# Packed loop bounds and a second block of scatters in flight, in a two-layer attention and mixture-of-experts kernel

**Profile.** One profiled execution on the slowest core, in us unless ns is written; L12 is line 12 of the kernel. 1 busy time (PEld: TensorE's weight loads), 2 busy tenths in 40 slices (PEclk: granted clock), 3 DMA queues, 4 the chain that ended last, 5 costly groups with the idle time before them and its releaser, 6 DMA issues.

```text
span 801.9 us, 16615 instructions
## 1 busy us (share of the span) xinstructions
PE 667.6 (83%) x4689; PEld 611.6 (76%) x4690; DVE 469.8 (59%) x1355; ACT 424.2 (53%) x1003; POOL 331.6 (41%) x459
## 2 busy tenths in 40 slices
PE   4889876798788988807777799996999999969994
PEld 3677765686677877705566799996999999969994
DVE  1475957533666666636776556763575656645662
ACT  3355533234555555506754564644676567656762
POOL 2123266672445564621333200783263536433533
PEclk9999987799999999967888999998999999989998
DMA  6600021444655455563320300357362625562422
GB/s 179 232 27 14 27 76 70 175 147 137 223 186 188 140 189 180 155 219 105 106 65 13 114 26 14 114 190 235 92 154 42 165 40 143 106 206 40 107 48 26
DMA packets 66819, 94.62 MB, mean 118 GB/s; under 512 B 7399, under 2 KB 57181, under 8 KB 66525
## 3 DMA queue, kind: packets, MB, share of 16 engines
q0 software_dynamic: 17312, 42.87, 19.2%
q1 hardware_dynamic: 40221, 42.37, 17.2%
q10 hardware_dynamic: 9248, 8.92, 3.6%
HBM read 60.60 MB, written 33.54 MB: 117 GB/s over the span
## 4 chain that ended last, share of the span: by engine, by line
PE 46%; POOL 13%; DMA 11%; issue 10%; DVE 9%; ACT 5%; SPq 3%; DVEq 1%; ACTq 1%; POOLq 0%
PE YY L908 14%; PE bank L898 12%; POOL xr L534 10%; DMA XG<-xr 4%; PE YY L669 4%; PE YY L835 4%; PE bank L669 4%; PE bank L827 3%; DMA yt<-Y,IDX 2%; PE bank L662 2%; PE bank L655 2%; DMA CTXS<-in_ctx 2%; DMA W1S<-in_L_ffn_ew 1%; DMA MI<-in_mask_Bx1xS_ik 1%; PE bank L844 1%
## 5 line engine op out<-in xcount | busy, mean ns | idle before, releaser
L1228 ACT ACTIVATE hH<-bank,BCOL 128x256 fp32r<-128x256 f32 x216 | 109.8, 508 | 80.1 <-PE bank L898 67.3
L495 POOL TENSOR_TENSOR rest<-mhalf 128x1 f32<-128x1 f32 x120 | 47.7, 399 | 197.4 <-DVE Y L1818 117.6
L1739 DVE TENSOR_TENSOR hL<-hF,hH 128x256 fp32r<-128x256 f32 x216 | 89.6, 425 | 57.6 <-ACT hF L1228 56.2
L534 POOL DMA_INDIRECT xr<-XNR,POSI x80 | 84.3, 1054 | 79.8 <-DVE POSI L1508 56.0
L1228 ACT ACTIVATE hF<-bank,BCOL 128x256 f32<-128x256 f32 x216 | 110.9, 513 | 0.0
L898 PE MATMUL bank<-xgH,even_w1h 128*128 128x256 f32 x288 | 81.0, 290 | 11.0 <-ACT hF L1228 8.4
L898 PE MATMUL bank<-xgH,even_w1l 128*128 128x256 f32 x288 | 78.9, 283 | 0.0
L599 POOL DMA_INDIRECT out_x<-Y,IDX x38 | 70.9, 1867 | 13.0 <-DVE Y L1818 8.4
L908 PE MATMUL YY<-even_w2h,hH 128*128 128x256 f32 x288 | 75.1, 285 | 0.0
L898 PE MATMUL bank<-xgL,even_w1h 128*128 128x256 f32 x288 | 72.1, 284 | 3.0 <-DVE xgL L1871 3.0
L908 PE MATMUL YY<-even_w2l,hH 128*128 128x256 f32 x288 | 74.3, 282 | 0.0
(11 more groups left out here) (258 smaller groups left out, 1882.2 us busy)
## 6 DMA issues: line engine op xcount, KB each, us to landing
XG<-xr SPq DMA_DIRECT2D x66, 136.0 KB
W1S<-in_L_ffn_ew POOLq DMA_DIRECT2D x8, 1024.0 KB, 8.7
W2S<-in_L_ffn_ew POOLq DMA_DIRECT2D x8, 1024.0 KB, 6.7
xr<-PAD SPq DMA_DIRECT2D x23, 272.0 KB
G<-yt SPq DMA_DIRECT2D x24, 256.0 KB, 3.5
XG<-xr SPq DMA_DIRECT2D x20, 272.0 KB, 2.8
CTXS<-in_ctx SPq DMA_DIRECT2D x16, 256.0 KB, 2.7
W1S<-in_L_ffn_eW ACTq DMA_DIRECT2D x13, 256.0 KB, 2.7
```

What stands on the lines that cost most here:

```text
L495: return pool.tensor_tensor(rest[:, cell:cell + 1], mhalf[:, 0:1], mhalf[:, 0:1], ALU.add)
L534: pool.indirect_dma_start(out=(xr0, xr1)[m.n], out_offset=bass.IndirectOffsetOnAxis(ap=POSI[:, k, t:t + 1], axis=0), in_=XNR[:, t, :], in_ ...
L1228: return act.activation(dst, pH[hc % m.hidden][:, 0:BLK], ACT.Relu, bias=cols(L + "sb1", q * m.HC + hc))
L1739: dve.tensor_tensor(hL[:, hc, :], hF[:, hc % m.hidden, :], hH[:, hc, :].bitcast(F32), ALU.subtract).then_inc(f["hL"], 1)
```

**Timings so far.**

- median of 3 runs: 801.14 us (800.15 to 804.48)
- profiled execution: 803.49 us, span 801.9 us
- TensorE busy: 667.6 us, 83% of the span
- VectorE, ScalarE busy: 469.8 us (59%), 424.2 us (53%)
- GpSimd busy: 331.6 us, 41%
- chain that ended last, by engine: PE 46%, POOL 13%, DMA 11%, issue 10%, DVE 9%

**Computes.**

```python
# mixture 1: E = 15 experts, hidden width 256, top 3
probs = softmax(xt @ router_W + router_b)
top_p, top_i = top_k(probs, 3)
h = relu(einsum('nd,edh->neh', xt, eW1) + eb1)
ye = einsum('neh,ehd->ned', h, eW2) + eb2
y = shared + einsum('ned,ne->nd', ye, cw)          # cw: top_p at the chosen experts, 0 elsewhere

# mixture 2: E = 8 experts, hidden width 1024, top 2
probs = sigmoid(flat @ router_w.T)
scores, idx = top_k(probs, 2)
h = relu(einsum('td,edh->teh', flat, ew1) + eb1)
eo = einsum('teh,eho->teo', h, ew2) + eb2
y = shared + einsum('teo,te->to', eo, comb)

x = x + tanh(g_xattn[0]) * attention0(layernorm(x), ctx)
x = x + tanh(g_ffn[0]) * mixture1(layernorm(x))
x = x + tanh(g_xattn[1]) * attention1(layernorm(x), ctx)
x = x + tanh(g_ffn[1]) * mixture2(layernorm(x))
```

**Change tried.** The bounds of four edges of the table are packed into one integer for each expert (six bits each, PKI), by two more VectorE operations when the tables are made. Each engine reads one such integer for a pair of experts, and takes the bounds out of it by register arithmetic, in both mixtures. In mixture 1 each half of each of the two output buffers has its own semaphore (four instead of two). GpSimd issues both halves of block r, then waits until both halves of block r - 1 have landed, and only then counts "carried" up by one; before, each half of block r waited for the same half of block r - 1 to land.

```diff
-def experts(eng, m, body):
+def experts(eng, m, body, edges):
     pairs = (m.E - 2) // 2
     with eng.Fori(0, pairs) as i:
-        body(2 * i + 1, 1, i + 1)
-        body(2 * i + 2, 0, i + 2)
-    for q in range(2 * pairs + 1, m.E + 1):
-        body(q, q % 2, q // 2 + 1)
+        a, b, c, _ = edges(eng, 2 * i)
+        body(2 * i + 1, 1, i + 1, a, b)
+        body(2 * i + 2, 0, i + 2, b, c)
+    e = edges(eng, 2 * pairs)
+    for k, q in enumerate(range(2 * pairs + 1, m.E + 1)):
+        body(q, q % 2, q // 2 + 1, e[k], e[k + 1])
...
-        def block_range(eng, m, q):
-
-            return table(eng, SBI, q - 1, 0, m.blocks), table(eng, SBI, q, 0, m.blocks)
+        def edges_of(eng, e):
+
+
+            v = table(eng, PKI, e, 0, 64 ** 4 - 1)
+            return v % 64, v // 64 % 64, v // 4096 % 64, v // 262144
...
-                def expert(q, par, n):
-                    first, n_blocks = table(sp, SBI, q - 1, 0, M0.blocks), table(sp, NBI, q - 1, 1, B * S // BLK)
+                def expert(q, par, n, lo, hi):
+                    n_blocks = table(sp, NBI, q - 1, 1, B * S // BLK)
                     with sp.Fori(0, n_blocks) as i:
-                        into(xr0[bass.ds((q - 1) * REGION + i * BLK, BLK), :], first + i)
+                        into(xr0[bass.ds((q - 1) * REGION + i * BLK, BLK), :], lo + i)
...
-            sp.wait_ge(r0["carried"], 2 * NI * table(sp, SBI, CE, 1, M0.blocks // 2) + NI + 1)
+            sp.wait_ge(r0["carried"], 2 * table(sp, SBI, CE, 1, M0.blocks // 2) + 2)
...
-            def put0(r, par):
-
-                moved = (r0["moved0"], r0["moved1"])
+            free0 = ((r0["free00"], r0["free01"]), (r0["free10"], r0["free11"]))
+
+            def landed(par, n):
+
                 for i in range(NI):
-                    if i == 0:
-                        pool.wait_ge(r0["yd"], r + B + 1)
-                    pool.wait_ge(moved[i], 16 * (r + 1))
-                    pool.wait_ge(r0["carried"], NI * r + i + 1)
-                    carry(6).then_inc(r0["carried"], 1)
+                    pool.wait_ge(free0[par][i], 16 * n)
+                carry(6).then_inc(r0["carried"], 1)
+
+            def put0(r, par, n):
+
+                pool.wait_ge(r0["yd"], r + B + 1)
+                pool.wait_ge(r0["carried"], r + 1)
+                carry(10)
+                for i in range(NI):
                     pool.indirect_dma_start(out=yt, out_offset=bass.IndirectOffsetOnAxis(ap=IDX0[:, par, i:i + 1], axis=0),
-                                            in_=Y0[:, par, i, :], in_offset=None).then_inc(moved[i], 16)
+                                            in_=Y0[:, par, i, :], in_offset=None).then_inc(free0[par][i], 16)
+                landed(1 - par, n)
             carry(6).then_inc(r0["carried"], 1)
             pairs = table(pool, SBI, CE, 1, M0.blocks // 2)
             with pool.Fori(0, pairs) as i:
-                put0(2 * i, 0)
-                put0(2 * i + 1, 1)
-            for i, done in enumerate((r0["moved0"], r0["moved1"])):
-                pool.wait_ge(done, 16 * (2 * pairs + 1))
-                pool.wait_ge(r0["carried"], 2 * NI * pairs + i + 1)
-                carry(6).then_inc(r0["carried"], 1)
+                put0(2 * i, 0, i + 1)
+                put0(2 * i + 1, 1, i + 1)
+            pool.wait_ge(r0["carried"], 2 * pairs + 1)
+            landed(1, pairs + 1)
...
-                def expert(q, par, n):
-                    lo, hi = block_range(pe, m, q)
+                def expert(q, par, n, lo, hi):
                     with pe.Fori(lo, hi) as r:
                         one(q, r, par)
-                experts(pe, m, expert)
+                experts(pe, m, expert, edges_of)
...
+                    n = E if m.n == 0 else E + 1
+                    link(dve.scalar_tensor_tensor(out=PK2[:, 0:n], in0=SBF[:, 1:n + 1], scalar=64.0, in1=SBF[:, 0:n],
+                                                  op0=ALU.mult, op1=ALU.add))
+                    link(dve.scalar_tensor_tensor(out=PKI[:, 0:n - 2], in0=PK2[:, 2:n], scalar=4096.0, in1=PK2[:, 0:n - 2],
+                                                  op0=ALU.mult, op1=ALU.add))
...
-                        dve.wait_ge(r0["carried"], NI * r + 1)
+                        dve.wait_ge(r0["carried"], r + 1)
...
-                dve.wait_ge(r0["carried"], NI * total + 1)
+                dve.wait_ge(r0["carried"], total + 1)
```

More of the change, by code:

```diff
@@ L158, in program @@
         mhalf = sb("mhalf", [P, NI])
-        rest = sb("rest", [P, 10])
+        rest = sb("rest", [P, 12])
         st = [sb(f"st{k}", [P, 2, NI, 6]) for k in range(3)]
@@ L193, in program @@
         SBI = sb("SBI", [P, CE + 1], I32)
+        PK2 = sb("PK2", [P, CE])
+        PKI = sb("PKI", [P, CE], I32)
         SLOT = sb("SLOT", [P, T, CE])
@@ L264, in program @@
         f0 = stage("mix0", MIX)
-        r0 = stage("ex0", "xg0 xg1 xt0 pad b2 w1h w1l w2h w2l h hT hL y yd meta carried moved0 moved1 g0 g1 sum")
+        r0 = stage("ex0", "xg0 xg1 xt0 pad b2 w1h w1l w2h w2l h hT hL y yd meta carried free00 free01 free10 free11 g0 g1 sum")
         f1 = stage("mix1", MIX + "yread hL pad room cw bw stored moved0 moved1 carried sq ve2 rstd2 xh")
@@ L417, in expert @@
                         sp.wait_ge(r0["pad"], 16 * M0.E)
-                experts(sp, M0, expert)
+                experts(sp, M0, expert, edges_of)
                 total = table(sp, SBI, M0.E, 1, M0.blocks)
@@ L436, in into @@
                     sp.dma_start(XG[:], tiles(src)).then_inc(f["xg"], 16)
-                def expert(q, par, n):
-                    first, n_blocks = table(sp, SBI, q - 1, 0, m.blocks), table(sp, NBI, q - 1, 1, B * S // BLK)
+                def expert(q, par, n, lo, hi):
+                    n_blocks = table(sp, NBI, q - 1, 1, B * S // BLK)
                     with sp.Fori(0, n_blocks) as i:
-                        into(xr1[bass.ds((q - 1) * REGION + i * BLK, BLK), :], first + i)
-                experts(sp, m, expert)
+                        into(xr1[bass.ds((q - 1) * REGION + i * BLK, BLK), :], lo + i)
+                experts(sp, m, expert, edges_of)
                 total = table(sp, SBI, m.E, 1, m.blocks)
@@ L540, in _ @@
                 pool.dma_start(out[B * S + i * P:B * S + (i + 1) * P, :], PAD[:, 0, 0:D]).then_inc(done, 16)
-            for i, done in enumerate((r0["moved0"], r0["moved1"])):
+            for i, done in enumerate((r0["free10"], r0["free11"])):
                 first = SPARE_ROW + i * P
@@ L587, in expert @@
                         load_first1(pool, q + 2)
-                    lo, hi = block_range(pool, m, q)
                     with pool.Fori(lo, hi) as r:
@@ L601, in expert @@
                                 in_=Y[:, i, :], in_offset=None, compute_op=ALU.add).then_inc(moved[i], 16)
-                experts(pool, m, expert)
+                experts(pool, m, expert, edges_of)
                 total = table(pool, SBI, m.E, 1, m.blocks)
@@ L1204, in blocks0, with expert @@
                 act.wait_ge(f["tables"], 1)
-                def expert(q, par, n):
-                    lo, hi = block_range(act, m, q)
+                def expert(q, par, n, lo, hi):
                     last = isinstance(q, int) and q == m.E
@@ L1220, in expert @@
                         second_high(q + 1, 1 - par)
-                experts(act, m, expert)
+                experts(act, m, expert, edges_of)
             def blocks(m, f, dest):
@@ L1687, in blocks0, with expert @@
                 rows_low(0)
-                def expert(q, par, n):
-                    lo, hi = block_range(dve, m, q)
+                def expert(q, par, n, lo, hi):
                     last = isinstance(q, int) and q == m.E
@@ L1708, in expert @@
                         second_low(q + 1, 1 - par)
-                experts(dve, m, expert)
+                experts(dve, m, expert, edges_of)
                 total = table(dve, SBI, m.E, 1, m.blocks)
-                dve.wait_ge(r0["carried"], NI * total + 1)
+                dve.wait_ge(r0["carried"], total + 1)
                 dve.tensor_scalar(IDX0[:, bass.ds(total % 2, 1), :], PAD[:, :, TOKEN:DX].rearrange("p i o -> p o i"),
```

**Forecast.** TensorE was taken to limit mixture 1. From 801.1 us, minus 5 (reads), 1.5 (mixture 2) and 4 (end of stage), plus 1.4 (1 for GpSimd's round, about 0.4 for table operations), came 792 us, range 784 to 800.

**Outcome.** Slower: a run takes 1.6% more time than it did.

| | before | changed |
|---|---|---|
| median of 4 runs each | 802.76 us | 814.96 us |
| profiled execution, its span | 803.49 us, 801.9 us | 815.14 us, 813.5 us |
| TensorE busy | 667.6 us | 673.8 us |
| granted TensorE clock, mean | 0.935 | 0.929 |
| chain that ended last | PE 46%, POOL 13%, DMA 11%, issue 10%, DVE 9% | PE 41%, POOL 17%, issue 13%, DVE 12%, DMA 6% |

The ratio is 1.0155, 95% interval 1.0117 to 1.0193: slower by 1.55%. The forecast was 792 us, so it missed in direction, and its range (784 to 800) did not hold the time.

A forecast was written before the change was run, and what follows sets the result against it.

The forecast's parts named there:

- the longer round: Mixture 1, GpSimd's marker, two issues, another marker, gaps and output: near 4.4 us, binding in some blocks, 1 us lost.
- The prediction's other side: Unpacking costs as much as the reads, longer GpSimd round adds 11 us over 16 blocks: 808 us; slower had chance 0.09.
- The reads: Mixture 1, TensorE's loop-bound reads before an expert's first matmul: four become one per pair, about 5 us gained over seven pairs.
- the register arithmetic: Unpacking the bounds after the one read was put at 0.2 us for a pair of experts.
- The end of the stage: End of mixture 1: the final block's scatters go out while the block before lands, gaining 4 us of 5.5.
- padding: The final block scattered in mixture 1 was taken for a padding block, its second half landing at 350.05 us.
- Mixture 2: Products fill TensorE; only three boundaries with late VectorE bias and weight work give about 0.5 us each: 1.5 us.
- The read of 0.30 us: One loop-bound read on VectorE's queue, seen as a piece of 0.30 us, used to price the reads saved.

**Why the prediction was wrong.**

**The main cause.** In mixture 1 the changed kernel is about 12 us slower because GpSimd tells VectorE that an output buffer is free only behind both scatter issues of a block, where the kernel before told it behind the first. That closes a ring: output 0.69 us, marker, issue 0.98, issue 0.97, marker, index write, next output, 4.54 us in all. The second buffer does not help. The buffer that VectorE waits for held the output of two blocks earlier, and GpSimd hardly ever had to wait for that to land (three times, 2.4 us in all); but it gives the signal for it only behind the issues of the block in between. TensorE could have delivered a block of the same expert every 3.75 us or so (3.74 to 3.79 us at the regular spacings of the kernel before). The 17 spacings between outputs of the same expert grew from 65.2 to 77.6 us, and that is the 12 us. With the new scatters alone the kernel took 811.97 us (ratio 1.0140); with the whole change but the release moved between the two issues the spacing fell from 4.56 to 3.85 us and the time to 804.62 us (ratio 1.0031, 0.9999 to 1.0064).

**The step that failed: the price of the longer round.** The prediction had this ring and put it at 4.4 us, near the 4.54 measured, but took it to bind only "in some blocks", for 1 us; it cost 12.4. The prediction had the number that decides beside it: two outputs of an expert stood 3.68 us apart. A ring of 4.4 us against a spacing of 3.7 binds at each block that follows another of its expert, and TensorE's result YY has one buffer in the program, so TensorE can't run ahead and let the slower boundaries between experts pay it back. The trace of the kernel before has 17 such spacings, and 17 x 0.7 = 12 us. The prediction's other side, 808 us, was built on this sum, with 16 blocks, and on a packing that wins nothing.

**The reads: 5 us expected, about nothing found.** The prediction took TensorE's 21.5 us of "issue", in which it reads the loop bounds, as the limit at the boundaries between experts. With the bounds packed and the scatters left as before that idle time did fall, to 6.4 us, but the boundary did not get shorter: 5.82 us before, 5.83 with this packing alone, which took 805.25 us against 801.61 (ratio 1.0028, 0.9985 to 1.0070). Another chain of about the same length ended there: VectorE's low half of the weights, then two transfers that ScalarE issues, then its activations. In the changed kernel's chain, at the end of an expert:

```profile
258.84 0.65 DVE mix_even_w2l L1689
...
259.65 0.39 ACTq L326
...
260.13 0.43 ACTq L327
...
261.46 0.36 ACT hF L1183
...
261.87 2.94 PE YY L844 x12
```

With one of ScalarE's two issues left out the boundary fell to 5.24 us with the packing, and to 5.43 us without it. At the last two boundaries, where no weights are left to issue, the packing alone cuts the spacings from 4.91 and 4.88 us to 3.80 and 3.78, 1.1 us for two reads. So the reads do cost TensorE time, more than the 0.30 us each that the prediction took; at the other boundaries that was paid in the shadow of ScalarE. The packing also gives something back where the prediction charged nothing: within an expert the median spacing is 3.85 us with the packing alone against 3.78 before, and 3.84 against 3.74 in the two kernels with one ScalarE issue left out, 1.2 to 1.7 us over 17 spacings. The prediction put the register arithmetic at 0.2 us for a pair of experts, a figure that no run shows; that this arithmetic is what takes the time within an expert is not shown either.

**The end of the stage: 4 us expected, 2 us found.** The prediction let the last block's scatters go out while those of the block before were still under way. From the first issue of the 31st block to the landing of the 32nd it was 350.05 - 338.46 = 11.6 us, and is 361.45 - 351.93 = 9.5 us. What remains is the ring again: the last block's output comes 4.54 us behind the one before it, and its transfer still takes 3.14 us to land. The prediction also misread that last block as padding; the trace has 32 outputs and 64 scatters, so it is a block of the last expert.

**Mixture 2: 1.5 us expected, nothing found.** From the first row load of mixture 2's experts to the end it is 250.0 us before and 250.3 after, and 249.8 to 250.0 in the kernels with the packing alone, with the scatters alone and with the release moved. The read of 0.30 us that the prediction priced starts at 583.74 us in the kernel before, and so ran while VectorE itself was at work on two operations of 2.28 us that follow each other without a gap:

```profile
583.11 2.28 DVE L1769 TENSOR_TENSOR even_w2l<-W2S,even_w2h 128x2048 fp32r<-128x2048 f32 x1
585.31 2.28 DVE L1763 TENSOR_TENSOR odd_w1l<-W1S,odd_w1h 128x2048 fp32r<-128x2048 f32 x1
```

They stand 2.20 us apart here and in the changed kernel (594.32 and 596.52), so this read, behind a running operation, cost nothing.

**What stays open.** The twelve boundaries between experts at which ScalarE issues weights grew by 2.9 us in the profiled execution of the changed kernel, most of it in four of 6.35 to 6.8 us. Around one of them the granted clock was 0.54 (near the lower of its two levels, 1.2 GHz), after TensorE had been busy for 0.39 of 3.6 us. The windows of the changed kernel (us, PE, PEld, DVE, ACT and POOL busy with counts, granted clock, DMA share, GB/s):

```profile
258.20:261.80 3.60, 0.39 (x4) 0.15 (x2) 1.97 (x4) 0.82 (x3) 2.29 (x3) 0.94 0.51 158
261.80:265.00 3.20, 3.13 (x15) 3.13 (x16) 1.63 (x5) 1.22 (x4) 0.60 (x2) 0.54 0.73 254
```

Twelve matmuls of the second layer took 2.94 us there, against 1.93 us at a boundary at full clock. In the other three of the four the clock was 0.65 to 0.68 over a stretch of 3 to 4 us. The profiled execution of the kernel before had one such boundary (7.35 us, at 0.67), and that of the kernel with the release moved had three (6.2 to 6.7 us, at 0.62 to 0.73). That of the kernel with the new scatters alone, whose ring is as long, took 69.8 us for the twelve boundaries, as the kernel before did (69.9). So the ring is not shown to cause them, and what sets their number from one execution to the next stays open.

With the release moved the kernel ends level with the kernel before and not below it. Part of that is seen: the wait for the block before to land moved with the release and stands ahead of the last block's second issue, so the end of the stage took 11.9 us there and not the 9.5 of the whole change. How the rest adds up is not shown.

**What to carry to other kernels.**

When a producer may reuse a buffer only after another engine's signal, add up the ring (work, signal, issues, signal back) and hold it against the spacing that the limiting engine could keep: each block for which the ring is longer pays the whole difference. Giving more room in flight does not help if the signal moves behind more work; send it ahead of the work that does not need it, and look at what the wait that comes with it then holds back. And idle time of the limiting engine is worth taking away only after the second-longest chain to the same point has been read: here two chains ended within a few tenths of a microsecond of each other.

**What the runs showed of the hardware.**

An indirect scatter of 128 rows kept GpSimd itself busy for 0.98 us (median of 64; the longest 1.24 us in the changed kernel, 1.50 us before), with two in a row 1.28 us from start to start in the ring above. The Trainium skill, "DMA: Bandwidth & Descriptors", section "SWDGE vs HWDGE vs iDMA", has it that for transfers issued from GpSimd a program on GpSimd computes the descriptors. The trace agrees in that an issue is GpSimd's own time and not only the transfer's, which took 2.4 us or more from issue to landing.

ScalarE's queue took 0.39 and 0.43 us for each of two plain transfers that it issued, on the path to its next activation. Two such issues held the boundary between experts about as long as TensorE's two register reads did: 5.83 us with the reads packed, 5.82 us without.
